# A third PSUM bank for gate and up, and odd slots for x statistics and weight pieces in an FP4 feed-forward pass

## What was changed

It moves the statistics of x and their square root on GpSimd one slot ahead from tile 6 on (XSTAT; tiles count from 0), and the weight pieces of slots 8 to 35 one slot back. In both cases they leave the even slots for odd ones. Gate and up of the up pass get three PSUM banks each (psg0, psu0), which take the place of the banks that psd uses in the down pass, and TensorE waits for the product three units back. ScalarE's two buffers for silu (sg0) stay two.

```diff
--- before.py
+++ after.py
@@ -50,6 +50,7 @@
 XSLOT = {-2: 0, -1: 1, 0: 3, 1: 4, 2: 5, 3: 6}
 XSLOT.update({t: 2 * t + 2 for t in range(4, NT)})
 XSTEP = {s: t for t, s in XSLOT.items()}
+XSTAT = {s - (t >= 4): t for s, t in XSTEP.items()}
 XROUND = {s + (s >= 6): t for s, t in XSTEP.items()}
 HSTEP = {90: (0, "A"), 92: (0, "B"), 94: (1, "A")}
 
@@ -61,7 +62,7 @@
     if s < 8:
         return min(11 + 2 * (s - 3), 19)
     if s < 36:
-        return 19 + (s - 8) // 4 + 1
+        return 19 + (s - 5) // 4
     if s < 68:
         return 26 + (s - 35) * 29 // 32
     return min(55 + (s - 67) * 13 // 16, NP)
@@ -319,6 +320,9 @@
     pst = ExitStack()
     PS = lambda n, c, d: pst.enter_context(nc.psum_tensor(n, [128, c], d))
     psd2 = PS("psd2", 1024, F32)
+    pst.close()
+    psg0 = [PS(f"psg0_{i}", 512, F32) for i in range(3)]
+    psu0 = [PS(f"psu0_{i}", 512, F32) for i in range(3)]
     pst.close()
     psg = [PS(f"psg{i}", 512, F32) for i in range(2)]
     psu = [PS(f"psu{i}", 512, F32) for i in range(2)]
@@ -539,11 +543,11 @@
                         t.wait_ge(*at("w_resident", last_piece(c, w)))
                 if c == 0:
                     t.wait_ge(*at("turned_out0", TURN0[("x", i)]))
-                if n >= 2:
-                    t.wait_ge(*at("h_made0", n - 2))
-                for w, ps, name in (("g", psg, "gate0"), ("u", psu, "gu0")):
+                if n >= 3:
+                    t.wait_ge(*at("h_made0", n - 3))
+                for w, ps, name in (("g", psg0, "gate0"), ("u", psu0, "gu0")):
                     for kk in range(DK):
-                        m = t.matmul(ps[n % 2][:, 0:mw], xqT0[i][:, kk * 128:(kk + 1) * 128],
+                        m = t.matmul(ps[n % 3][:, 0:mw], xqT0[i][:, kk * 128:(kk + 1) * 128],
                                      Wc[w][c % 3][:, kk * mw:(kk + 1) * mw],
                                      start=(kk == 0), stop=(kk == DK - 1))
                     done(m, name, n)
@@ -980,7 +984,7 @@
                 s.wait_ge(*at("gate0", n))
                 if n >= 2:
                     s.wait_ge(*at("h_made0", n - 2))
-                done(s.activation(sg0[n % 2][:, 0:mw], psg[n % 2][:, 0:mw], AF.Silu),
+                done(s.activation(sg0[n % 2][:, 0:mw], psg0[n % 3][:, 0:mw], AF.Silu),
                      "silu0", n)
             if XSTEP.get(k - 1, -1) >= 0:
                 i = XSTEP[k - 1]
@@ -1324,13 +1328,13 @@
             if n >= 4:
                 v.wait_ge(*at(f"st_h{n % 4}", n - 4))
             done(v.tensor_tensor(hc[n % 4][:, 0:mw], sg0[n % 2][:, 0:mw],
-                                 psu[n % 2][:, 0:mw], ALU.mult), "h_made0", n)
+                                 psu0[n % 3][:, 0:mw], ALU.mult), "h_made0", n)
 
         for s in range(SLOTS):
+            if XSTAT.get(s, NT) + 2 < NT:
+                statistics(XSTAT[s] + 2)
             if s in XSTEP:
                 t = XSTEP[s]
-                if t + 2 < NT:
-                    statistics(t + 2)
                 if 0 <= t + 1 < NT:
                     inverse_x(t + 1)
                 if t >= 0:
@@ -1624,8 +1628,8 @@
             if s in (10, 16, 22, 28):
                 n = "qkvo"[(s - 10) // 6]
                 landed(g.dma_start(out=s_a[n], in_=dw[n]), "st_a", n)
-            if s in XSTEP:
-                t = XSTEP[s]
+            if s in XSTAT:
+                t = XSTAT[s]
                 if t + 2 < NT:
                     i = t + 2
                     g.wait_ge(*at("x_var0", i))
```

## The computation

```python
def fp4_quant_dequant(x):
    xb = x.reshape(shape[:-1] + (shape[-1] // BLOCK, BLOCK))
    scale = jnp.max(jnp.abs(xb), axis=-1, keepdims=True) / 6.0
    scale = jnp.maximum(scale, jnp.float32(1e-12))
    xn = xb / scale
    idx = jnp.searchsorted(_MID, jnp.abs(xn))
    q = _GRID[idx] * jnp.sign(xn) * scale
...
def _L0_ffn_ref(x, w_gate, w_up, w_down):        # x [2048, 1024] a core, I = 2816
    gate = fp4_linear(x, w_gate)                  # both operands quantised
    y = fp4_linear(x, w_up)
    h = jax.nn.silu(gate) * y
    return fp4_linear(h, w_down)
...
x = x + 0.5 * _L0_ffn_ref(_layernorm(x), w_gate, w_up, w_down)
x = x + _L0_attn_ref(_layernorm(x), Wq, Wk, Wv, Wo, Wg1, Wg2, gamma, beta)
x = x + 0.5 * _L0_ffn_ref(_layernorm(x), w_gate, w_up, w_down)
```

## Baseline

| | us |
|---|---|
| median of three runs | 1582.0 (1579.48 to 1589.29) |
| the profiled execution | 1585.54, span 1584.0 on its slowest core |
| TensorE matmul busy | 1368.3 (86%) |
| VectorE busy | 1118.9 (71%) |
| ScalarE busy | 796.8 (50%) |
| GpSimd busy | 348.1 (22%) |
| matmuls of gate and up in the up pass (L546) | 183.3 + 171.8 |

### One profiled run, no edit

One profiled execution on the slowest core, in us unless ns is written; L12 is line 12 of the kernel. 1 busy time (PEld: TensorE's weight loads), 2 busy tenths in 40 slices (PEclk: granted clock), 3 DMA queues, 4 the chain that ended last, 5 costly groups with the idle time before them and its releaser, 6 DMA issues.

```text
span 1584.0 us, 26585 instructions; the slowest of 8 cores (1572.9 to 1584.0 us)
## 1 busy us (share of the span) xinstructions
PE 1368.3 (86%) x8800; PEld 753.6 (48%) x8800; DVE 1118.9 (71%) x1518; ACT 796.8 (50%) x1013; POOL 348.1 (22%) x365
## 2 busy tenths in 40 slices
PE   0455778999996999997999999957999999999996
PEld 0232333555553454455666666633545545455553
DVE  7975774888765999935666777645776776777762
ACT  5683553888753665534555555433434433433431
POOL 5541221655531323301122222110000000000000
PEclk9977998999998999998999999979999999999998
DMA  7459695687852589823233321183001001001000
GB/s 196 152 158 213 150 155 168 189 251 231 279 193 78 163 264 321 274 79 140 91 118 117 149 96 45 51 289 124 27 28 54 28 28 50 31 27 41 28 14 27
DMA packets 53574, 202.50 MB, mean 128 GB/s; under 512 B 6144, under 2 KB 8448, under 8 KB 48448
## 3 DMA queue, kind: packets, MB, share of 16 engines
q1 hardware_dynamic: 52896, 192.15, 36.1%
q0 software_dynamic: 544, 8.65, 4.9%
HBM read 143.89 MB, written 73.92 MB: 138 GB/s over the span
## 4 chain that ended last, share of the span: by engine, by line
PE 63%; DVE 19%; issue 7%; DMA 6%; ACT 3%; DVEq 1%; POOL 1%; SPq 1%; ACTq 0%; POOLq 0%
PE psd L635 10%; PE psg L614 9%; PE psu L614 9%; PE psg L546 6%; PE psP L702 6%; PE psu L546 6%; DMA s_h<-hc 4%; PE psd L570 4%; PE psP L723 4%; DVE bmh L1261 2%; DVE hq L1279 2%; PE psT L520 2%; DVE wbm L1261 2%; PE psT L590 2%; DVE wq L1279 2%
## 5 line engine op out<-in xcount | busy, mean ns | idle before, releaser
L1616 POOL TENSOR_TENSOR wl<-wl,wiv 128x1024 f32<-128x1024 f32 (+1 forms) x68 | 174.5, 2566 | 182.2 <-DVE wiv L1267 182.2
L546 PE MATMUL psg<-Wcg,xqT 128*128 128x512 bf16 (+1 forms) x768 | 183.3, 385 | 31.8 <-DVE hc L1326 29.5
L614 PE MATMUL psg<-Wg,xqT 128*128 128x512 bf16 (+1 forms) x768 | 168.9, 363 | 4.1 <-DVE hA L1429 2.7
L546 PE MATMUL psu<-Wcu,xqT 128*128 128x512 bf16 (+1 forms) x768 | 171.8, 367 | 0.0
L614 PE MATMUL psu<-Wu,xqT 128*128 128x512 bf16 (+1 forms) x768 | 168.4, 362 | 0.0
L570 PE MATMUL psd<-Wd,hqT 128*128 128x512 bf16 x704 | 160.5, 385 | 0.0
L635 PE MATMUL psd<-Wd,hqT 128*128 128x512 bf16 x704 | 156.9, 383 | 1.4 <-ACT hqT L1087 1.4
L546 PEld LDWEIGHTS psg<-Wcg,xqT 128*128 128x128 bf16 x768 | 75.8, 103 | 106.8 <-issue 48.4
L520 PE MATMUL psT<-ident,wq 128*128 128x128 bf16 x528 | 47.6, 242 | 88.6 <-DVE wq L1279 62.3
L1326 DVE TENSOR_TENSOR hc<-sg,psu 128x512 f32<-128x512 f32 x96 | 60.2, 636 | 80.6 <-PE psu L546 34.0
L546 PEld LDWEIGHTS psu<-Wcu,xqT 128*128 128x128 bf16 x768 | 76.8, 100 | 82.1 <-issue 8.5
(11 more groups left out here) (138 smaller groups left out, 2556.9 us busy)
## 6 DMA issues: line engine op xcount, KB each, us to landing
hin<-s_h SPq DMA_DIRECT2D x16, 1408.0 KB, 9.0
s_h<-hc SPq DMA_DIRECT2D x80, 256.0 KB, 4.8
xin<-x SPq DMA_DIRECT2D x32, 512.0 KB, 8.1
wl<-wgate SPq DMA_DIRECT2D x22, 512.0 KB, 4.4
wl<-wup SPq DMA_DIRECT2D x22, 512.0 KB, 4.4
wl<-wdown SPq DMA_DIRECT2D x16, 512.0 KB, 4.9
s_x<-xin SPq DMA_DIRECT2D x16, 512.0 KB, 7.1
xl<-s_x SPq DMA_DIRECT2D x16, 512.0 KB, 7.3
```

What stands on the lines that cost most here:

```text
L546: m = t.matmul(ps[n % 2][:, 0:mw], xqT0[i][:, kk * 128:(kk + 1) * 128], Wc[w][c % 3][:, kk * mw:(kk + 1) * mw], start=(kk == 0), stop=(kk ...
L614: m = t.matmul(ps[n % 2][:, 0:mw], xT[:, kk * 128:(kk + 1) * 128], z["W" + w][:, DK * m0 + kk * mw:DK * m0 + (kk + 1) * mw], start=(kk == ...
L1616: done(g.tensor_tensor(wb(x), wb(x), over16(iv, nb), ALU.mult), scaled or name + "_scaled", *key)
```

## A guess before measuring

The prediction took the 8.96 us x loop as the floor and TensorE's 2.55 us weight wait as removable; six groups saved about 15 us of 1582.0 us, giving 1567 us, range 1554 to 1582.

## Measured

The kernel now needs 1.1% less time.

The kernel with the change takes 0.9889 of the time before (95% interval 0.9848 to 0.993), which is 1564 us on the 1582.0 us of before. The ratio compares undisturbed executions of both (two of the kernel with the change); in others, of either kernel, one die ran slower, and these are left out. The profiled execution has spans of 1549.6 to 1565.8 us, in the mean 1558.7 us over the eight cores against 1577.4 us before.

A forecast was written before the change was run, and what follows sets the result against it.

The forecast's parts named there:

- The loop of x as the floor of the short half: First walk of the up pass: the x loop keeps its 8.96 us, so the half without a weight piece stays.
- The long half, from one x transpose to the next with a weight piece between, loses its wait of 2.55 us and takes 9.7 us: First walk of the up pass: the 12.23 us half loses about TensorE's 2.55 us wait for quantised weights, leaving 9.7 us.
- Six groups of 2.55 us, 15 us in all: First walk, slots 10 to 33: six groups of four slots each save 2.55 us, about 15 us.
- TensorE's 28.7 us of waiting for quantised weights as what is at stake: First walk of the up pass: TensorE waited 28.7 us for quantised weights, 11 times, said to agree with the saving.
- The third bank counts nothing: Up pass: the third bank lets TensorE run one unit further ahead, but nothing was counted for it.
- the two long waits in the walk: First walk: two waits, 22.6 us in all, stay because VectorE itself waits for a store of h to free its buffer.
- the full second walk: Second walk of the up pass: TensorE is busy all 138 us at full clock, so it neither gains nor gives time back.
- The statistics as a load on VectorE: First walk: statistics move with the weight piece to the odd slot, where VectorE otherwise waits; no separate size given.
- Slower by denser stores, the way named for the other side, up to 1590 us: First walk: shorter slots press h stores against weight casts, buffer waits double by 22.6 us; 0.06 chance of over 1% slower.

## Looking back

### Why the prediction came out right, and which of its steps did not

The main cause of the measured outcome, 0.9889 of the time before, is that statistics and weight pieces together left the slots in which VectorE scales x: that shortened the stretches that hold a weight piece, and it also delayed the last of the four DMAs with which GpSimd casts the attention weights; with that cast issued sooner the gain is lost. With these two moves alone, on two banks, the kernel took 0.9902 of before, and the walk from the fourth to the last x transpose fell from 158.5 to 145.7 us. The full change has 143.2 us there. The third bank adds 3.7 us behind it, at the end of the up pass (49.2 to 45.5 us, the same with the banks alone). Together, 15.3 + 3.7 us is the 18.7 us by which the mean span of the cores fell, within half a us. The point forecast of 1567 us lies 3 us from the 1564 us measured, and that closeness is partly luck: it was built from one term of 15 us, and the runs found other terms that come to nearly the same.

**The loop of x as the floor of the short half: right.** The prediction said that the half without a weight piece keeps its 8.96 us. It has 8.95 us after.

**The long half, from one x transpose to the next with a weight piece between, loses its wait of 2.55 us and takes 9.7 us: right place, but not by that wait.** It took 12.23 us before and takes 10.5 us. VectorE is busy 9.86 of 10.49 us there, so the weight piece filled the idle time of the odd slot and then went over it by 1.5 us. TensorE's wait for the weights became 1.27 us, but it now waits 1.08 us for the scaled x at the end of the half, 2.35 us in all. What the half gained is TensorE's busy time, 9.68 us before and 8.12 us after: the granted clock was 0.86 in the half before and 1.00 after, and the matmuls behind the weight transpose took 1.89 us instead of 3.27 us.

**Six groups of 2.55 us, 15 us in all: the sum held by luck, with other terms.** The two moves alone saved 12.8 us of the walk. An undisturbed long half gives 1.7 us, and the three in the middle of the walk gave 4.3 us together; the rest came where the prediction had no term: 3.0 us in the half with the longest store wait (24.8 to 21.8 us), 1.5 us in the first gap of the walk, and 4.0 us in its last three.

**TensorE's 28.7 us of waiting for quantised weights as what is at stake: wrong.** Six of the 11 waits, 15.9 us, lie ahead of the x transpose of tile 4, where the change does little (14.2 us after). Only five lie in halves that the change acts on, so there are five groups and not six, and 12.8 us and not 28.7. The first two and the last of the six, then the first and the last of the five, before, core 6:

```profile
83.78 1.01 PE L520 MATMUL psT<-ident,wq 128*128 128x128 bf16 x8 [4.01 <-DVE wq L1279]
86.94 1.01 PE L520 MATMUL psT<-ident,wq 128*128 128x128 bf16 x8 [2.15 <-DVE wq L1279]
...
115.35 0.61 PE L520 MATMUL psT<-ident,wq 128*128 128x128 bf16 x8 [1.74 <-DVE wq L1279]
...
135.66 1.01 PE L520 MATMUL psT<-ident,wq 128*128 128x128 bf16 x8 [2.55 <-DVE wq L1279]
...
235.40 1.01 PE L520 MATMUL psT<-ident,wq 128*128 128x128 bf16 x8 [2.55 <-DVE wq L1279]
```

That these 12.8 us equal the 12.8 us that the two moves saved is a coincidence, since the saving has the terms of the paragraph before. The row is no measure of it either: it reads 32.2 us after on the slowest core, in a kernel that is 1% faster. A wait is booked on what the engine stands at, and when VectorE waits for a store on that core, TensorE now stands at the weights that come behind it (13.0 us in one piece) instead of at the product.

**The third bank counts nothing: wrong.** Three banks alone gave 0.9935 of the time before. The prediction looked only at the two long waits in the walk and at the full second walk. Behind the last weight transpose VectorE prepares h for the down pass between its products, and there TensorE stopped three times for a product before (3.32, 2.48 and 1.07 us) and twice after (4.17 and 1.07 us). In the walk three banks alone saved 4.9 us, 2.8 of them in the half of the long store wait, where TensorE makes one more unit while VectorE waits; beside the two moves only 2.5 us of that are left (145.7 to 143.2 us). That rests on the traces: the intervals of 0.9889 and 0.9902 overlap.

**The statistics as a load on VectorE: wrong.** The prediction took both moves as one relief of VectorE. The weight pieces alone brought the long half to 10.5 us and yet took 1.0008 of the time before; the statistics alone took 0.9983. Much of the statistics' worth lies on GpSimd, whose list holds their root and the casts of the attention weights: moving the root by one slot set the fourth cast back. With both moves and that one cast issued sooner (20.9 us behind the third instead of 29.0 us) the kernel took 1.0007, all of the gain lost. With the weight pieces alone and the casts held back (27.0 us apart instead of 22.7 us) it took 0.9941.

**Slower by denser stores, the way named for the other side, up to 1590 us: it did not happen here, but the mechanism is real.** It is the casts that decide it, not the density of the stores: with the same slots, the two moves on two banks, VectorE's store waits in the walk are 16.9 us, and 29.4 us with only the fourth cast sooner, where the slowest core had a span of 1590.0 us. In the full change they are 15.1 us, against 18.4 us before.

The Trainium skill, "DMA: Bandwidth & Descriptors", section "SWDGE vs HWDGE vs iDMA", states that a DMA which changes the type can be issued from GpSimd only. Here all four casts are issued from GpSimd, and no run tried another engine; if the rule holds, their time can be set only by where they stand in GpSimd's list and by what GpSimd waits for, which is what the runs with the casts held and with the fourth cast sooner changed.

### What to carry to other kernels

When work is moved from one slot to another, look at every engine's list for what stands behind it, DMA issues above all: here a root of 1.6 us on GpSimd, which waits for the statistics of its slot, was moved by one slot and so set the time of a cast, and that time was worth the whole gain. Test the parts of a change apart and then each suspected cause alone: two parts that each measure zero may be worth 1% together. Before a further PSUM bank is counted for nothing, read the end of the stage too, where the consumer of the bank has other work between.

### What the runs showed of the hardware

While a cast from HBM to HBM ran (4 MB of f32 to 2 MB of bf16), some stores of another queue landed only about when the cast did, and where two casts overlapped, only with the second. One cast alone, with both moves on two banks, core 1 (the issue of the first cast, the store of h issued 0.2 us behind it, and that store's time to landing):

```profile
116.03 0.64 POOL L1627 DMA_DIRECT2D s_aq<-wq  x1
...
L398 SPq DMA_DIRECT2D s_h<-hc x1: 319/319/319, 116.2 to 116.2; - x1
...
DMA to landing us min/median/max: 29.3/29.3/29.3
```

That cast took 28.9 us, so it landed at 144.9 us, and the store of 256 KB at 145.5 us; VectorE stood 10.45 us for it. With the fourth cast issued 7.5 us before the third had landed, the stores issued at 197.4 and 199.6 us took 41.3 and 43.1 us, which is until about the landing of the fourth cast at 240.2 us (214.41 + 25.8), and VectorE stood 24.2 us. That one cast alone holds a store is read from the landing times only; the overlap was made by a run that moved nothing but the fourth cast. The median store of that core in the walk took 5.9 us. On the four cores of that run with an overlap of 5.8 to 7.5 us the slowest store took 40.4 to 43.1 us, on its other four, with 0.4 to 3.6 us, 28.5 to 30.0 us, and on all cores of the other kernels 26.9 to 33.3 us. On core 1 the DMA engines were busy 0.92 of the 40 us from 200 to 240 us and moved 118 GB/s, against 0.82 and 165 GB/s without the overlap. The Trainium skill, "DMA: Bandwidth & Descriptors", section "Queues, rings and completion order", states that each DMA engine takes turns between its queues, packet by packet. No run here shows the order of the packets, so how a cast comes to hold one store for that long, while others land in 2 to 6 us, stays open.
